# Attention score products on 64-row halves of TensorE, with keys and queries split once and packed through DRAM

## The edit

Keys and queries are projected with the plain weights, once for all heads (two f32 matmuls a row), rounded on ScalarE and subtracted on VectorE into `parts`. Six stores write the rounded part and the remainder to a DRAM tensor `packed`, in which each channel has four rows. From it five loads per group of four heads fill `k_packed` and `q_pairs`. A head now has its 32 rows in a half of 64 partitions that it shares with one other head, whose rows are zero in `q_pairs`. Each score product contracts over 64 rows, and the order of heads is changed so that successive products, a maximum one and a shifted one in turn, lie on opposite halves.

```diff
-KEY_AT = (61, 62, 66, 67, 74, 75, 87, 89)
+KEY_AT = (61, 62)
...
+            def pack(row, core):
+                if core is None:
+                    sp.wait_ge(aux_stored, 32)
+                for part in range(2):
+                    sp.wait_ge(rounded_ready, row * 2 + part + 1)
+                    sp.dma_start(packed[part, :, 0, :], parts[:, part, 0, :].bitcast(F32)).then_inc(parts_stored, 16)
+                    sp.dma_start(packed[part, :, (1, 2)[part], :], parts[:, part, 0, :].bitcast(F32))\
+                        .then_inc(parts_stored, 16)
+                for part in range(2):
+                    sp.wait_ge(parts_ready, row * 2 + part + 1)
+                    sp.dma_start(packed[part, :, (2, 1)[part], :], parts[:, part, 1, :].bitcast(F32))\
+                        .then_inc(parts_stored, 16)
+                sp.wait_ge(parts_stored, row * 16 * 6 + 16 * 6)
+                if core is None:
+                    sp.wait_ge(zero_rows, 16)
+                for g in range(HG):
+                    if core is not None and g >= 1:
+                        sp.wait_ge(s2_mm, core * NQ + 16 * (g + 1))
+                    heads = packed.rearrange("a p b n -> a (p b) n")
+                    sp.dma_start(k_packed[:, g, :].bitcast(F32), heads[0, g * P:(g + 1) * P, :])\
+                        .then_inc(packed_landed[g], 16)
+                    for j in range(HJ):
+                        sp.dma_start(q_pairs[QR * j:QR * (j + 1), g, j % 2, :].bitcast(F32),
+                                     heads[1, g * P + QR * j:g * P + QR * (j + 1), :]).then_inc(packed_landed[g], 16)
...
                     for j in range(HJ):
-                        r = QR * j + 3 * HD
-                        sp.dma_start(q_quads[r:r + 2, g, j, :].bitcast(F32),
+                        r = QR * j + 3
+                        sp.dma_start(q_pairs[r:r + 5:4, g, j % 2, :].bitcast(F32),
                                      shiftT[2 * j:2 * j + 2, g % 2, :].bitcast(F32)).then_inc(shift_landed[g % 2], 16)
+                if has_next:
+                    pack(i + 1, i)
...
-            def query_quads(row, g):
-                pool.wait_ge(parts_ready, row * 2 * HG + 2 * g + 2)
-                nc.gpsimd.tensor_tensor(q_quads[:, g], kq_parts[:, 2 * g + 1, :].bitcast(F32).unsqueeze(1)
-                                        .broadcast_to([P, HJ, S]),
-                                        const("quad_mask").unsqueeze(2).broadcast_to([P, HJ, S]), ALU.mult)\
-                    .then_inc(quads_ready, 1)
...
             # ScalarE and VectorE, keys(row)
-                for r in range(2 * HG):
...
-                    nc.scalar.activation(rounded[:, r % 2, :], bank[:, key_bank(r), :], ACT.Identity,
-                                         scale=sel[:, 0:1], bias=sel[:, 2:3]).then_inc(rounded_ready, 1)
...
-                    V.scalar_tensor_tensor(kq_parts[:, r, :], bank[:, key_bank(r), :],
-                                           const(("k_sel", "q_sel")[r % 2])[:, 1:2],
-                                           rounded[:, r % 2, :].bitcast(F32), ALU.mult, ALU.add)\
-                        .then_inc(parts_ready, 1)
+                for part in range(2):
...
+                    nc.scalar.activation(parts[:, part, 0, :], bank[:, 6 + part, :], ACT.Identity)\
+                        .then_inc(rounded_ready, 1)
...
+                    V.tensor_tensor(parts[:, part, 1, :], bank[:, 6 + part, :], parts[:, part, 0, :].bitcast(F32),
+                                    ALU.subtract).then_inc(parts_ready, 1)
...
             # TensorE, keys(row)
-                    mm(bank[:, key_bank(r), :], rep_w[:, 1 - r % 2, r // 2].rearrange("p j c d -> p (j c d)"),
-                       hT[:, :], start=True, stop=True).then_inc(qkproj_mm, 1)
+                    mm(bank[:, 6 + part, :], msa_w[:, (1 - part) * P:(2 - part) * P], hT[:, :], start=True, stop=True)\
+                        .then_inc(qkproj_mm, 1)
...
+            def key_rows(g, j):
+                return k_packed[2 * QR * (j // 2):2 * QR * (j // 2 + 1), g, :]
+
+            def query_rows(g, j):
+                return q_pairs[2 * QR * (j // 2):2 * QR * (j // 2 + 1), g, j % 2, :]
...
+        def max_head(a):
+            return a // (HJ * NT), a // HJ % NT, (0, 2, 1, 3)[a % HJ]
+
+        def exp_head(m):
+            return m // (HJ * NT), m // HJ % NT, (2, 0, 3, 1)[m % HJ]
...
-                if j == t == 0:
-                    pe.wait_ge(quads_ready, i * HG + g + 1)
+                if a % (HJ * NT) == 0:
+                    pe.wait_ge(packed_landed[g], i * 16 * LOADS + 16 * LOADS)
...
-                mm(bank[:, a % 2, :], tile(q_quads[:, g, j], t), k_part(g), start=True, stop=True)\
+                mm(bank[:, a % 2, :], tile(query_rows(g, j), t), key_rows(g, j), start=True, stop=True)\
                     .then_inc(max_mm, 1)
...
-                mm(bank[:, 2 + m % 2, :], tile(k_part(g), t), q_quads[:, g, j],
+                mm(bank[:, 2 + m % 2, :], tile(key_rows(g, j), t), query_rows(g, j),
                    start=True, stop=True).then_inc(s2_mm, 1)
...
             # TensorE, softmax_row
                 for s in range(HEAD, SLOTS):
                     row, a = max_tile(i, following, s)
-                    if row is not None:
-                        max_scores(row, a, has_ahead)
                     for stage in stages:
                         stage.go_on(s)
+                    if i is not None and s % 16 == SHIFT % 16 and SHIFT <= s < SHIFT + 16 * HG:
+                        shift_rows(i, (s - SHIFT) // 16, has_next)
+                    if row is not None and s % 2 == 0:
+                        max_scores(row, a, has_ahead)
+                    if i is not None and 0 <= s - LAG_S2 < NQ:
+                        shifted_scores(i, s - LAG_S2)
+                    if row is not None and s % 2 == 1:
+                        max_scores(row, a, has_ahead)
```

More of the change, by code:

```diff
@@ L100 @@
 for _name, _n in (("ident", P), ("causal", P), ("blockdiag", P), ("half_mask", HEADS // 2), ("cos", 4 * HD),
-                  ("sin", 4 * HD), ("k_sel", 3), ("q_sel", 3), ("quad_mask", HJ), ("rank", E), ("ones", P),
+                  ("sin", 4 * HD), ("first_two", 1), ("rank", E), ("ones", P),
                   ("tile_starts", TILES), ("slot_tiles", SLOT_TILES), ("upto", E * E), ("tokens", TILES),
@@ L127, in constants @@
     put("sin", 0.5 * np.concatenate([-np.sin(ang), np.sin(ang)], -1))
[L130 to L134, removed]
+    put("first_two", p % HD < 2)
     put("rank", np.broadcast_to(np.arange(E) - E, (P, E)))
@@ L226, in build @@
         vones = sb("vones", [P, NT, HEADS, QR])
-        rounded = sb("rounded", [P, 2, S], F32R)
-        kq_parts = sb("kq_parts", [P, 2 * HG, S], F32R)
-        q_quads = sb("q_quads", [P, HG, HJ, S], F32R)
+        parts = sb("parts", [P, 2, 2, S], F32R)
+        k_packed = sb("k_packed", [P, HG, S], F32R)
+        aux = sb("aux", [P, 2, S])
+        packed = nc.dram_tensor("packed_rows", (2, P, 4, S), F32).ap()
+        q_pairs = sb("q_pairs", [P, HG, 2, S], F32R)
         negmax = sb("negmax", [P, HG, HJ, NT])
@@ L286, in build @@
         zeroed = sem("zeroed")
+        zero_rows = sem("zero_rows")
         silu_c = sem("silu_c")
@@ L332, in build @@
         parts_ready = sem("parts_ready")
-        quads_ready = sem("quads_ready")
+        aux_ready = sem("aux_ready")
+        aux_stored = sem("aux_stored")
+        parts_stored = sem("parts_stored")
+        packed_landed = [sem(f"packed_landed{g}") for g in range(HG)]
         max_mm = sem("max_mm")
@@ L386, in build @@
         EXPS = NQ
-        PREPARED = 1 + 2 * HG + 1
+        PREPARED = 2
         SLOTS = NQ + LAG_S2 + LAG_PV
-        KEYS_67 = 6
-        def key_bank(r):
-            return 6 + r % 2 if r < KEYS_67 else 5
+        LOADS = 1 + HJ
         def max_tile(i, following, s):
@@ L445, in _ @@
             load(router_b[:, :], a["gate_b"].unsqueeze(0).broadcast_to([P, E]))
+            sp.wait_ge(aux_ready, 2)
+            for part in range(2):
+                sp.dma_start(packed[part, :, 3, :], aux[:, part, :]).then_inc(aux_stored, 16)
+            sp.dma_start(q_pairs[:, :, :, :].rearrange("p a b n -> p (a b) n").bitcast(F32),
+                         aux[:, 1, :].unsqueeze(1).broadcast_to([P, HG * 2, S])).then_inc(zero_rows, 16)
             sp.wait_ge(mod_ready, 1)
@@ L459, in next_mod, with softmax_row @@
                 load_mod(row)
-            def softmax_row(i, has_before, has_inputs):
+            def pack(row, core):
[22 more added lines that the diff above has]
+                                     heads[1, g * P + QR * j:g * P + QR * (j + 1), :]).then_inc(packed_landed[g], 16)
+            def softmax_row(i, has_before, has_inputs, has_next):
                 for g in range(HG):
@@ L479, in _ @@
             next_mod(1)
-            softmax_row(0, False, True)
+            pack(0, None)
+            softmax_row(0, False, True, True)
```

(70 more changed lines are left out.)

5 lines of the change are left out of this document (1 added, 4 removed).

## The computation

```python
def _msa(x, w_qkv, w_proj):                      # x: (8, 512, 128) after modulation and layer norm
    qkv = (x @ w_qkv).reshape(b, n, 3, H, DK)    # H = 16, DK = 8
    q, k, v = (qkv[:, :, i].transpose(0, 2, 1, 3) for i in range(3))
    attn = softmax(einsum('bhnd,bhmd->bhnm', q, k) / sqrt(DK))
    y = einsum('bhnm,bhmd->bhnd', attn, v).transpose(0, 2, 1, 3).reshape(b, n, d)
    return y @ w_proj
```

## Baseline

| | |
|---|---|
| median time | 1079.31 us |
| profiled execution | 1082.48 us, span 1080.4 us |
| granted TensorE clock, mean | 0.939 |
| busy share of the span | PE 83%, DVE 66%, ACT 45%, POOL 34% |
| maxima, L1426 DVE | 512 of 683 ns |
| exponentials, L760 ACT | 512 of 597 ns |
| score products, L1020 and L1045 PE | 512 each, 479 and 483 ns (overlapped) |
| key and query projections, L949 PE | 64, of two passes each |
| their rounding, L711 ACT | 64 of 777 ns |
| their remainder, L1326 DVE | 64 of 747 ns |
| query masking, L566 POOL | 32 of 3774 ns |
| chain that ended last | PE 42%, DVE 22%, issue 21%, POOL 9%, ACT 4%, DMA 0% |

### Its profile

How to read it: one execution, slowest core, us unless ns; L and a number is a source line. 1 busy time by engine, 2 the same in 40 slices (tenths; PEclk the granted TensorE clock), 3 DMA queues, 4 the chain that set the end, 5 groups by cost and what they waited for, 6 DMA issues and landing times.

```text
span 1080.4 us, 16980 instructions
## 1 busy us (share of the span) xinstructions
PE 894.5 (83%) x5122; PEld 474.3 (44%) x5123; DVE 707.9 (66%) x1803; ACT 485.8 (45%) x914; POOL 372.2 (34%) x285
## 2 busy tenths in 40 slices
PE   4544799898899889888988898889888879854996
PEld 1222354345434544354435343544354335333996
DVE  3346689478847894688568856886689477423453
ACT  2003135813572357235823573267326725622663
POOL 2316402631363135413541345134513412012565
PEclk9677799999999999999999999999999998976999
DMA  2000000000200010002000200010001000054442
GB/s 77 1 10 7 1 2 18 2 1 3 57 1 1 1 57 1 0 1 57 1 0 1 57 1 0 1 57 1 0 2 41 1 1 33 10 163 148 120 130 63
DMA packets 25544, 30.45 MB, mean 28 GB/s; under 512 B 4595, under 2 KB 20872, under 8 KB 25504
## 3 DMA queue, kind: packets, MB, share of 16 engines
q1 hardware_dynamic: 21600, 20.74, 7.4%
q0 software_dynamic: 3328, 8.41, 2.2%
q10 hardware_dynamic: 576, 0.79, 0.2%
HBM read 19.19 MB, written 10.73 MB: 28 GB/s over the span
## 4 chain that ended last, share of the span: by engine, by line
PE 42%; DVE 22%; issue 21%; POOL 9%; ACT 4%; POOLq 0%; DVEq 0%; DMA 0%; ACTq 0%; SPq 0%
DVE negmax L1426 9%; PE bank L837 6%; PE bank L1020 6%; PE bank L1060 6%; PE bank L949 5%; PE bank L1045 5%; PE bank L860 4%; POOL out L654 3%; PE bank L823 3%; DVE stats L1193 2%; DVE norm L1214 2%; DVE scores_m L1235 2%; ACT exps L760 1%; PE bank L888 1%; DVE rot L1282 1%
## 5 line engine op out<-in xcount | busy, mean ns | idle before, releaser
L760 ACT ACTIVATE exps<-bank 128x512 f32<-128x512 f32 x512 | 294.3, 597 | 256.7 <-PE bank L1045 251.3
L1426 DVE TENSOR_REDUCE negmax<-bank 128x1 f32<-128x512 f32 x512 | 339.9, 683 | 43.1 <-PE bank L1020 41.9
L1020 PE MATMUL bank<-kq_parts,q_quads 128*128 128x512 f32 x512 | 241.3, 479 | 51.8 <-DVE negmax L1426 46.4
L1045 PE MATMUL bank<-q_quads,kq_parts 128*128 128x512 f32 x512 | 241.5, 483 | 13.0 <-ACT exps L760 12.8
L1020 PEld LDWEIGHTS bank<-kq_parts,q_quads 128*128 128x128 f32 x512 | 97.0, 191 | 222.7 <-DVE negmax L1426 183.5
L536 POOL TENSOR_TENSOR rstd<-vareps,minus_half 128x4 f32<-128x4 f32 x40 | 40.7, 1018 | 439.3 <-DVE vareps L1207 439.3
L566 POOL TENSOR_TENSOR q_quads<-kq_parts,table 128x2048 fp32r<-128x2048 f32 x32 | 120.7, 3774 | 131.0 <-DVE kq_parts L1326 131.0
L1060 PE MATMUL bank<-exps,vones 128*32 128x512 f32 x1024 | 136.0, 604 | 10.7 <-ACT yT L765 10.7
L1045 PEld LDWEIGHTS bank<-q_quads,kq_parts 128*128 128x128 f32 x512 | 96.0, 190 | 89.9 <-ACT exps L760 63.0
L1235 DVE TENSOR_TENSOR scores_m<-bank,table 128x1024 f32<-128x1024 f32 x64 | 78.1, 1221 | 33.2 <-PE bank L837 32.9
L837 PE MATMUL bank<-q_blocks,kT 64*128 64x512 f32 x256 | 76.9, 678 | 10.3 <-DVE scores_m L1235 6.4
(11 more groups left out here) (165 smaller groups left out, 1093.2 us busy)
## 6 DMA issues: line engine op xcount, KB each, us to landing
q_blocks<-slots SPq DMA_DIRECT2D x40, 192.5 KB, 2.5
x<-in_x SPq DMA_DIRECT2D x8, 256.0 KB, 8.2
rows<-modulation SPq DMA_DIRECT2D x8, 256.0 KB, 8.1
q_quads<-shiftT SPq DMA_DIRECT2D x128, 4.0 KB
exps<-in_w SPq DMA_DIRECT2D x1, 2048.0 KB, 9.3
mod_bc<-modulation SPq DMA_DIRECT2D x8, 192.0 KB, 3.1
slots<-q_blocks SPq DMA_DIRECT2D x5, 192.5 KB, 4.5
slots<-q_blocks ACTq DMA_DIRECT2D x4, 192.5 KB, 4.5
```

The lines of the kernel that those rows point to most:

```text
L760: nc.scalar.activation(exps[:, w % EXP_RING, j, :], bank[:, 2 + m % 2, :], ACT.Exp, scale=SCALE)\
L1020: mm(bank[:, a % 2, :], tile(q_quads[:, g, j], t), k_part(g), start=True, stop=True)\
L1045: mm(bank[:, 2 + m % 2, :], tile(k_part(g), t), q_quads[:, g, j], start=True, stop=True).then_inc(s2_mm, 1)
L1426: V.tensor_reduce(negmax[:, g, j, t:t + 1], bank[:, a % 2, :], AX, ALU.max, negate=True)\
```

## Timing with the edit

Slower: a run takes 12.6% more time than it did.

The changed kernel takes 1216.12 us, the median of four runs (1212.98 to 1222.78), beside 1080.82 us for the kernel before: a ratio of 1.126, 95% interval 1.121 to 1.131. The change makes the kernel 12.6% slower. Of the kernels further down, one, the changed kernel with its maximum product moved back, has two of its four executions (1205.0 and 1212.7 us) counted as slow, more than 1.5% above its fastest; comparisons with it go by the other two, 1190.9 us.

A forecast was written before the change was run, and what follows sets the result against it. TensorE was taken as near full beside exponentials, TensorE and VectorE beside maxima. Savings of 5.4, 4 and 2, about 11 us a row, 77 for seven rows, plus 7 at the start, gave 995; eased to 1003 us, range 960 to 1055.

The forecast's parts named there:

- a fall only behind a stall for DMA: Granted clock, in the slower case: falls in the gap when rows stall about 20 us at slot 88; slower 0.09.
- two halves run together, 4 us a row: Score products, 11.7 us a row: those on opposite halves pair where both are ready; a third counted, 4 us.
- Fewer projections, no masking: Each row: six of eight projections removed, about 5.4 us; six VectorE remainders lost, 4.5 us, of which 2 counted.
- the trip through DRAM: Before slot 88: 1.5 MB stored in about 8 us, first loads 4, fitting in about 26 us.
- strongest way to slower: Each 256 KB transfer costs 4.5 us in turn; trip 36 us, rows stall about 20 at slot 88; 1130 us; slower 0.09.
- The start: Start of the kernel: first maxima no longer wait for GpSimd's masking, 7 us saved.
- 82 us as a row: Middle of the pipeline: a row takes 82 us, with TensorE busy 73 and VectorE 57.
- The eight projections: Each row: six of eight are removed; they hold 8.7% of the chain, 7.1 us, so about 5.4 us go.
- the score products: Each row: they hold 14.3% of the chain, 11.7 us, of which a third, 4 us, was counted as saved.

## Afterwards

### Why the prediction was wrong

Forecast were 1003 us, measured 1216 us, 12.6% slower instead of 7% faster.

**The main cause: products on 64 rows bring TensorE's clock down.** With the packing and the head order of the change, but each maximum product in its old place and all products over 128 rows, the kernel took 1066.5 us at a mean granted clock of 0.936. The same kernel with products on alternating halves of 64 rows took 1190.9 us (1200.2 over all its executions) at 0.802 and 0.790. That is 124 us for the rows alone; with the products in their new place it is 95 us (1121.2 to 1216.1), without the packing 123 us (1154.9 to 1278.0). In the changed kernel about a third of a middle row runs at 1.2 GHz, and there the weighted values, which the change leaves alone, take 1.86 us a tile instead of about 1.0. The prediction had no term for the clock; it named a fall only behind a stall for DMA. That step failed: it took the clock of the kernel before (0.98 over a row) as given, although the change halves the rows of 1024 products. The clock is large enough to be the whole of this loss, by an estimate: on halves a row of 128.2 us had a mean clock of 0.76, so 0.24 / 0.5 of it, 61 us, ran at 1.2 GHz; up to half of that, 31 us, can be lost, and the row was 22.8 us longer than over 128 rows (105.4).

**Why the clock falls.** In the prediction's terms TensorE would merely have less to do. The runs show more: with every product on the same 64 rows, so that no two run together, TensorE was busy without a gap for a stretch of 12 us and stayed at 1.2 GHz, and the kernel took 1413.5 us at a clock of 0.704. A control that differs only in reading 128 rows took 1154.9 us at 0.925. At one point of the program both have a pause of 0.97 us, and over the 12 us that end with it TensorE was busy for 9.75 us in the control and 9.89 on one half; behind it the control goes on at full clock and the other does not. So the rows in use count, not only the time that the engine is busy. How the clock is set from them stays open. (In the kernel on one half two of four heads repeated the data of the other two; whether data matter was not tried. The kernel on alternating halves reads the same data as its control.) The Trainium skill's page "TensorE: Matmul & The Clock Gate", section "What's actually happening", says that the clock is set by how busy TensorE has been of late, and does not say how a matmul on part of the rows counts. On a reading of busy as occupied time, these two kernels contradict it, and the measurement decides. The changed kernel with every product issued twice fits this: its clock was 0.913 instead of 0.819 and its time the same, 1219.0 us, so the clock gave back what 1024 extra products took.

**The overlap brought nothing at full clock.** The step "two halves run together, 4 us a row" was right in its mechanism: two products start at 560.07 us and end together after 0.49 us. The Trainium skill, page "TensorE: Matmul & The Clock Gate", section "Part 3: Packing small matmuls — row/col tiling", says that several small matmuls, placed on tiles of the array, run in it at the same time; for two products in different row groups the trace agrees. The step was wrong in its gain. A product waits for one of two PSUM banks, and those come free when VectorE has taken a maximum (0.68 us) or ScalarE an exponential (0.60 us). At full clock, with the maximum product in its old place, the stretch from the output projection to the gate's product takes 35.4 us over 128 rows and 36.8 on halves. Where only exponentials run, four products take 3.10 and 3.09 us, and on halves TensorE waits 0.68 us for ScalarE instead of 0.46. At the low clock the overlap counts: without the packing the kernel took 1278.0 us on halves in turn and 1413.5 with all products on one half.

**A second cost, not in the sum: the place of the maximum product.** The change also moves that product behind the slot's transposes and projections. An engine takes its work in order, so it waits for their operands, often VectorE's own, and VectorE then waits for it: in one case the transpose ahead of the product waited 1.45 us for VectorE's norm, and VectorE then 1.33 us for the product. Over 128 rows with the packing this costs 55 us (1066.5 to 1121.2), and VectorE's idle time before its maxima rises from 39 to 124 us. On halves it costs 25 us (1190.9 to 1216.1; 16 by all executions), so the two losses are not additive. The new order of heads and of products together, put into the kernel before, cost 76 us; what the order of heads alone costs no run shows. The move stands in the diff, and the prediction's sum has no price for it: a failed step of its own.

**The packing is a gain, of about the forecast kind and less than its size.** Fewer projections, no masking: forecast were about 7 us a row, measured are 4 (the mean of six rows went from 109.0 to 105.0 us with packing over 128 rows, the new head order and the maximum product in its old place) and 12 us in all (1078.6 to 1066.5), since the start is longer. Of the trip through DRAM the prediction was right: in the changed kernel stores issued at 605.01 us have landed by 611.43, and the first product that needs the data comes at 628.01. Its strongest way to slower, stalls on this trip and 1130 us, named the right side by a mechanism that is not there.

**The start was forecast 7 us shorter and is 12 us longer** up to the first output projection (71.68 us before, 83.47 after). The prediction took the 7 us from the end of the masking and showed no row for them. The delay comes with the packing: the four kernels without it reach that point at 70.9 to 71.7 us, the five with it at 80.6 to 89.1. In the changed kernel 2.5 MB of filling transfers stand in the queue ahead of the small load of the modulation columns, and ScalarE waits 22.7 us for that one; no run took this fill away by itself.

**The row was taken too short.** The prediction took 82 us as a row; it is 109.1 us, since the load bursts recur in every fourth slice, not every third. Its shares of the chain were of three quarters of a row. The eight projections hold 6.5% of the chain of a whole row, 7.1 us, as counted; the score products hold 15.4%, 16.8 us instead of 11.7, so a third of them would have been 5.6 us and not 4, and the sum hardly moved by it.

### What to carry to other kernels

Before splitting the contraction to run half products together, ask what ends the wait in front of each: where two PSUM banks and a reader of 0.6 to 0.7 us pace the products, overlap freed TensorE's time for nothing, and products on fewer rows cost the clock for all other matmuls. Price the granted clock as a term of its own, and any moved issue on an in-order engine as another. When a change bundles several ideas, undo them one at a time: here the packing with its head order was 1.3% faster and hidden under a loss ten times its size.

### What the runs showed of the hardware

- The granted clock followed the rows in use: TensorE busy 12.00 of 12 us with half-row products in the mix stayed at 0.50, and the control with products over 128 rows, busy 10.78 of 12 us, at 1.00. Over the whole kernels it was 0.704 and 0.925.
- Two products on opposite halves of the rows started together and ended together after 0.49 us, the time of one.
- Half products on the two halves in turn cost 123 us over the control with 128 rows (1154.9 us), all of them on one half 259 us (1278.0 and 1413.5 us, clock 0.802 and 0.704).
- 1024 added products of 512 columns changed the time by 3 us (1216.1 to 1219.0), with the clock up from 0.819 to 0.913.
